# A Mamba and FFN kernel on eight cores: kinds of steps and places of all stages laid out anew

## The chip, the cores and the metric

The kernel runs on the 8 cores of one Trainium2 chip. The batch of 32 rows is split, 4 rows a core, and the cores don't talk to each other. The time is that of the slowest core in device microseconds (us). Half a per cent is 2.46 us.

## The reference

For each batch row (512 tokens, 256 features) a layernorm gives `xn`, and the result is `x + attn(xn) + ffn(xn)`:

```python
xz = layernorm(xn) @ W_in;  xi, z = split(xz)          # 512 inner features each
xc = silu(causal_conv4(xi) + conv_b)
dt_lo, B, C = split(xc @ W_xp)                          # 16 states
delta = softplus(dt_lo @ W_dt + dt_bias)
h_t = h_{t-1} * exp(delta_t * A) + (delta_t * xc_t) * B_t     # per feature and state
y_t = sum_n h_t[n] * C_t[n];   y = (y + xc * D_skip) * silu(z)
attn = y @ W_out + xn
ffn  = (silu(xn @ Wg) * (xn @ Wu)) @ Wd                 # hidden 768, int weights / 127
```

## The kernel before

**Tiling.** Features lie on the 128 partitions, the 512 tokens along the free dimension. A batch row has 4 tiles of 128 inner features (CT), and each tile has 16 states, taken in 8 pairs. One pair of one tile is a **step**: 32 steps a row, 128 in all, numbered 0 to 127 (step 8 is row 0, tile 1, pair 0).

**A step** has five parts:
- ScalarE writes the decays, exp(delta * A), for the two states (`decays`, L922 to L945, the writes L941).
- The **drive**, (delta * u) times B, is one multiplication of 128 x 1024 values: by VectorE (`drives`, L1107) or by GpSimd (`pool_drive`, L1246).
- VectorE runs the **scan** (L1137) over decays and drive into `h`, a ring of 8 buffers.
- GpSimd **weighs** `h` with C (L1233), one step at a time, or two neighbouring steps in one instruction where they are `joined`.
- TensorE adds the weighed `h` into `y_du` in PSUM by transposes (`add_step`, L725).

**Kinds of steps.** STEP_KINDS has a letter for each step. `d`: VectorE writes the drive to the one PSUM buffer `drive`, so it waits until the last `d` step's scan has read it; the decays go to a ring of 4 SBUF buffers. `s`: VectorE writes the drive into `h`, the decays go to the one PSUM tile `decay_p`. `p`: the same, but GpSimd writes the drive. ScalarE may write `decay_p` only when the scan of the last `s` or `p` step is done (L930).

**Stages.** All else is stages of a row. STATS, RSTD, NORM, VAR, XN, XN2, SUM are the layernorms; LN, LN2 turn the normalised tokens; XI i, Z i are the products with W_in; TAP 3i to 3i+2 are the three taps of the convolution of tile i on VectorE, each adding to what the one before wrote; XSILU, XP (x @ W_xp), SPREAD (B and C of the first two pairs, spread over the partitions by TensorE and copied to BC by ScalarE), DT i (delta), DU i (delta times u, on GpSimd), DUP i (ScalarE's copy of DU i to PSUM, where VectorE's drives of the tile read it, L891), DIRECT i (u times D_skip), YGATE i (y times silu(z)), TURN i, GATE, FFNSILU, UP, DOWN, OUT. The other pairs of B and C come to BC by DMA from `rows_out`.

**The order is written out by hand.** Each stage has in FIRST_PLAN to LAST_PLAN (one for each row) a number for each engine (TensorE, ScalarE, VectorE, GpSimd): the step of its row at which that engine issues it, where it may be negative, so that a row's first stages run among the steps of the row before. `stages_of` (L283) sorts by it. DRIVE_SPOTS has for each step where its drive is issued: 8 means right after scan (or weighing) 8, 8.5 right ahead of 9. Each engine works its queue strictly in that order, and semaphores hold what depends on another engine. Two TensorE result banks (`BANKS`) serve all stages in turn; `banks_of` assigns them from the order. SyncE's queue is not laid out in these tables.

## Time and profile before

| | |
|---|---|
| median of 3 runs | 492.58 us (492.55 to 494.19) |
| profiled execution | 490.62 us, slowest core's span 488.5 us |
| spans of the cores | 483.9 to 488.5 us |
| VectorE busy on the slowest core | 456.9 us |
| TensorE, GpSimd, ScalarE busy | 455.5, 427.1, 363.6 us |

Times within the execution count from the start of the slowest core's span. The view of groups tells how much there is of a kind of instruction; the timeline shows each with its start and duration, and in brackets the idle time before it and what ended that. The timeline names tiles and not steps; which step an instruction is follows from its place in the order that the tables give.

### The profile page before, as it was taken

What the parts mean: (1) busy time and instruction counts of PE and PEld (TensorE: products, weight loads), DVE (VectorE), ACT (ScalarE), POOL (GpSimd) and SP (SyncE); (2) the same over time, 40 slices, a digit from 0 to 9 for tenths busy, and PEclk for the clock granted to TensorE, in tenths of its full rate; (3) what the DMA queues carried; (4) which work ended last, traced back from release to release, by engine and by line L of the source; (5) the groups of instructions that cost most, each with busy time, mean ns of one, the idle gap of its engine ahead of it and who ended that gap; (6) DMA issues with size and microseconds to landing.
All of it is one profiled execution on the core that took longest, in us unless ns stands there. A gap on an engine that the chain in (4) does not pass through costs nothing.

```text
span 488.5 us, 6314 instructions; the slowest of 8 cores (483.9 to 488.5 us)
## 1 busy us (share of the span) xinstructions
PE 455.5 (93%) x2184; PEld 329.4 (67%) x2184; DVE 456.9 (94%) x364; ACT 363.6 (74%) x544; POOL 427.1 (87%) x187
## 2 busy tenths in 40 slices
...
GB/s 170 254 177 299 126 0 43 2 1 49 191 261 283 36 21 24 21 2 43 50 267 300 138 44 1 44 1 0 55 201 248 251 23 65 0 1 1 1 0 43
DMA packets 16799, 45.63 MB, mean 93 GB/s; under 512 B 1264, under 2 KB 11376, under 8 KB 12928
## 3 DMA queue, kind: packets, MB, share of 16 engines
...
## 4 chain that ended last, share of the span: by engine, by line
PE 45%; POOL 15%; DVE 14%; issue 10%; ACT 9%; DMA 5%; SPq 1%; DVEq 0%; ACTq 0%; POOLq 0%
PE y_du L725 13%; PE general L584 11%; POOL h L1233 11%; PE general L591 10%; DVE h L1137 8%; PE general L624 4%; DMA BC<-rows_out 3%; PE general L613 3%; DVE drive L1107 3%; POOL h L1246 3%; PE general L637 2%; ACT decay L941 2%; DMA W_in<-w_in 2%; ACT decay_p L941 2%; DVE CPRE L1024 1%
## 5 line engine op out<-in xcount | busy, mean ns | idle before, releaser
L1233 POOL TENSOR_TENSOR h<-h,BC 128x1024 f32<-128x1024 f32 (+1 forms) x114 | 297.1, 2625 | 37.1 <-ACT BC L865 18.2
L725 PEld LDWEIGHTS y_du<-eye,h 128*128 128x128 f32 x1024 | 133.0, 154 | 46.3 <-issue 26.4
L725 PE MATMUL y_du<-eye,h 128*128 128x128 f32 x1024 | 148.7, 300 | 11.6 <-POOL h L1233 7.8
L1137 DVE TENSOR_TENSOR_SCAN h<-decay,drive 128x1024 f32<-128x1024 f32 x65 | 147.9, 2276 | 1.0 <-issue 0.2
L1137 DVE TENSOR_TENSOR_SCAN h<-decay_p,h 128x1024 f32<-128x1024 f32 x61 | 138.7, 2274 | 2.7 <-issue 2.0
L941 ACT ACTIVATE decay_p<-DELTA,negA 128x511 f32<-128x511 f32 x122 | 79.1, 680 | 46.4 <-DVE h L1137 46.2
L941 ACT ACTIVATE decay<-DELTA,negA 128x511 f32<-128x511 f32 x134 | 88.2, 710 | 1.1 <-DVE h L1137 1.1
L1107 DVE TENSOR_TENSOR drive<-y_du,BC 128x1024 f32<-128x1024 f32 x65 | 79.4, 1221 | 2.5 <-ACT y_du L891 1.5
L751 ACT ACT_TABLE_LOAD x45 | 57.7, 1283 | 2.5 <-PEq L1314 1.7
L1246 POOL TENSOR_TENSOR h<-YGT,BC 128x1024 f32<-128x1024 f32 x24 | 56.9, 2369 | 0.0
L584 PE MATMUL general<-XNT,W_g 128*128 128x512 f32 x96 | 52.5, 681 | 4.0 <-ACT Z L744 2.8
L584 PE MATMUL general<-XNT,W_u 128*128 128x512 f32 x96 | 52.8, 692 | 0.9 <-DVE HG L1040 0.9
L591 PE MATMUL general<-W_d,HG 128*128 128x256 f32 x192 | 49.3, 412 | 0.6 <-DVE HG L1040 0.6
L1246 POOL TENSOR_TENSOR h<-XC,BC 128x1024 f32<-128x1024 f32 x20 | 47.4, 2368 | 0.0
L591 PEld LDWEIGHTS general<-W_d,HG 128*128 128x128 f32 x192 | 38.8, 208 | 6.8 <-issue 1.4
L624 PE MATMUL general<-W_in,XHT 128*128 128x128 f32 x256 | 35.6, 301 | 2.0 <-DVE CPRE L1024 1.2
L624 PEld LDWEIGHTS general<-W_in,XHT 128*128 128x128 f32 x256 | 34.1, 215 | 4.4 <-issue 4.3
L1024 DVE SCALAR_TENSOR_TENSOR CPRE<-general,vecs,CPRE 128x511 f32<-128x511 f32 (+2 forms) x39 | 28.8, 744 | 6.7 <-ACT CPRE L808 5.8
L591 PE MATMUL general<-W_out,YGT 128*128 128x256 f32 x128 | 34.5, 422 | 0.2 <-ACT YGT L918 0.2
L584 PEld LDWEIGHTS general<-XNT,W_u 128*128 128x128 f32 x96 | 19.8, 219 | 21.9 <-issue 19.6
L584 PEld LDWEIGHTS general<-XNT,W_g 128*128 128x128 f32 x96 | 18.9, 215 | 22.4 <-issue 15.1
L613 PE MATMUL general<-XHT,W_in 128*128 128x512 f32 x56 | 30.0, 676 | 2.8 <-issue 1.4
...
## 6 DMA issues: line engine op xcount, KB each, us to landing
...
```

What stands on the lines that cost most here:

```text
L584: last = pe.matmul(bank[0:w.shape[-1], :], w, moving(c), start=(c == 0), stop=(c == tiles - 1))
L591: last = pe.matmul(bank[:, t * D:(t + 1) * D], moving(c)[:, (2 * half + t) * P:(2 * half + t + 1) * P], weight(c), start=(start and c == t ...
L613: last = pe.matmul(bank[:, :], W_in[:, c, i * P:(i + 1) * P], XHT[:, c, :], start=(c == 0), stop=(c == KD - 1))
L624: last = pe.matmul(bank[:, t * P:(t + 1) * P], XHT[:, c, t * P:(t + 1) * P], W_in[:, c, DI + i * P:DI + (i + 1) * P], start=(c == 0), stop ...
L725: last = pe.matmul(yT[:, t * P:(t + 1) * P], h[:, (STEPS * b + s) % H_RING, j, t * P:(t + 1) * P], eye[:, :], is_transpose=True, start=(pa ...
L751: act.preload_act_table_set(needed)
L941: last = nc.scalar.activation(place[:, j, 1:L], DELTA[:, tile, 1:L], ACT.Exp, scale=negA[:, tile, n:n + 1])
L1024: nc.vector.scalar_tensor_tensor(out=CPRE[:, i, j:L], in0=bank[:, 0:L - j], scalar=taps[:, i, K - 1 - j:K - j], in1=CPRE[:, i, j:L], op0=A ...
L1107: nc.vector.tensor_tensor(made, du_from.to_broadcast([P, 2, L]), b_from, ALU.mult).then_inc(drive_made, 1)
L1137: nc.vector.tensor_tensor_scan(h[:, g % H_RING, :, :].rearrange("p a b -> p (a b)"), decayed.rearrange("p a b -> p (a b)"), driven.rearran ...
L1233: nc.gpsimd.tensor_tensor(hs, hs, BC[:, n + 1 - steps:n + 1, 2:2 + states, :], ALU.mult).then_inc(weighted, steps)
L1246: nc.gpsimd.tensor_tensor(h[:, g % H_RING, :, :], du(tile).to_broadcast([P, 2, L]), BC[:, n, 0:2, :], ALU.mult).then_inc(pool_drive_made, 1)
```

## The change

The tables are replaced, and the order of waits ahead of some instructions; no instruction's work changes but for who makes a drive and which weighings are joined. The kinds and places of drives:

```diff
 STEP_KINDS = [
-    ["ddddddsd", "ddpdpsdp", "pdpdppds", "sdpdpdpd"],
-    ["pdpdsspd", "dpddpdsp", "dpddpddd", "ddpdpdpd"],
-    ["dsdsppdp", "dpddpdpd", "ppdpdddp", "pdsdpdpd"],
-    ["dpsdpdsd", "psdpdpds", "dsdppdpd", "sdpdpdsd"],
+    ["ddddddpd", "ddpdpddp", "pdpdppdp", "sdsdpdpd"],
+    ["pdpddspd", "dpddpddp", "ppddpddd", "ddpdpdpd"],
+    ["sdsdppdp", "dspdsdpd", "ppdpdsdp", "pdpdpdpd"],
+    ["dpsdpdsd", "pddpdpds", "dsdppdpd", "sdpdpdsd"],
 ]
 DRIVE_SPOTS = [
-    [[-1, 0.5, 1, 2.5, 3.5, 4.5, 5, 6], [7.5, 8.5, 6.5, 10, 8.5, 12.5, 12.5, 11.5], [13, 15.5, 15, 17.5, 16.5, 18.5, 21.5, 21.5], [23, 23, 21, 26, 26.5, 27.5, 27.5, 29.5]],
+    [[-1, 0, 1.5, 2.5, 3, 4.5, 4, 6], [7, 8, 4.5, 10, 6.5, 12.5, 13.5, 11.5], [13.5, 15.5, 15, 18.5, 15, 17, 20, 17], [23, 23, 23.5, 25, 24, 28, 25.5, 29]],
...
 WEIGH_JOINED = [
-    ["....j..j", "......j.", ".......j", "........"],
-    ["j......j", ".......j", ".j.j....", ".......j"],
-    ["...j.j.j", ".j.....j", ".......j", "...j...j"],
-    [".......j", ".j.j....", ".....j..", ".j.j...."],
+    ["....j..j", ".....j..", ".......j", "......j."],
+    ["j.....j.", "..j.j..j", ".j......", ".......j"],
+    ["...j..j.", "......j.", ".....j.j", "....j..j"],
+    ["........", "j.j.....", ".j......", ".j.j...."],
 ]
```

A mark counts only where it isn't on the last pair of a tile; so 14 weighings are joined before and 18 after. `p` steps: 44 and 46. After has 6, 23, 48, 74 and 90 in addition, and 26, 73 and 76 no more.

Of the four plans, which change in nearly every number, these entries of the first row are spoken of below (TensorE, ScalarE, VectorE, GpSimd):

```diff
-    ("XI", 0): (-92.8, -77.2, None, None), ...  ("XI", 2): (-90.3, -58.7, None, None),
+    ("XI", 0): (-100.2, -72.3, None, None), ... ("XI", 2): (-94.8, -66.3, None, None),
-    ("DIRECT", 0): (None, -44.6, None, None), ("DIRECT", 1): (None, 3.2, None, None),
+    ("DIRECT", 0): (None, -34.5, None, None), ("DIRECT", 1): (None, 3.9, None, None),
-    ("DU", 1): (None, None, None, 0.3), ("DU", 2): (None, None, None, 2), ("DUP", 0): (None, 2.7, None, None),
+    ("DU", 1): (None, None, None, -3.7), ("DU", 2): (None, None, None, 9.4), ("DUP", 0): (None, 3, None, None),
-    ("SPREAD", 0): (-71.2, 1.75, None, None), ... ("SOFT", 0): (None, -37.6, None, None),
+    ("SPREAD", 0): (-71.8, 0.45, None, None), ... ("SOFT", 0): (None, -37.2, None, None),
-    ("XP", 1): (-79.4, -37.1, None, None), ... ("UP", 2): (24.7, None, 26.4, None),
+    ("XP", 1): (-81.1, -38.5, None, None), ... ("UP", 2): (24, None, 26.7, None),
```

And as orders in the queues, which follow from the tables (E n are ScalarE's decays of step n, D and S VectorE's drive and scan, W and PD GpSimd's weighing and drive, A TensorE's add; .1 is the stage of row 1):

```
ScalarE   before  XSILU3 SOFT XP1 DT0 DT1 E0 E1 SPREAD0 E2 SPREAD1 SPREAD2 DUP0 LN0 E3 DIRECT1 SPREAD3
          after   XSILU3 XP1 SOFT DIRECT0 DT0 DT1 E0 SPREAD0 E1 E2 SPREAD1 SPREAD2 E3 DUP0 LN0 DIRECT1 SPREAD3
GpSimd    before  W0 DU1 W1 W2 DU2 W3 W5+4 W6 RSTD.1 PD10
          after   DU1 W0 W1 W2 W3 PD6 PD10 W5+4 RSTD.1 W6 PD12
ScalarE   before  E14 LN2_1.1 GATE3 E15 XI0.1 XI1.1
          after   E14 LN2_0.1 SUM0.1 E15 GATE3 LN2_1.1 DUP2 XI0.1 E16 XI1.1
VectorE   before  S19 S20 S21 D22 D23 S22 S23 D24 D25 S24
          after   S19 S20 D22 S21 S22 S23 D24 D25 D26 S24
GpSimd    before  W29 PD32 W30 W31 PD34 W33+32 W34 DU1.1 PD38 W35 W36
          after   W29 PD32 PD34 W31+30 W33+32 W34 DU1.1 W35 W36 PD38
VectorE   before  S46 D48 S47 TAP0.2 .. TAP5.2 S48 TAP6.2 .. TAP11.2 YGATE1.1 D50 S49
          after   D46 S46 S47 TAP0.2 .. TAP5.2 S48 TAP6.2 .. TAP11.2 S49 YGATE1.1 D50
TensorE   before  A44 XI0.2 XI1.2 A45 XI2.2 A46 XI3.2 A47
          after   A43 LN2_1.2 XI0.2 XI1.2 A44 XI2.2 XI3.2 A45 A46 A47
VectorE   before  D86 S86 S87 D89 UP0.2 S88     ... S95 D96 S96 S97
          after   D86 S85 S86 S87 D89 S88 S89 UP0.2 ... S95 D96 S96 D98 S97
ScalarE   before  E95 DT2.3 E96 DIRECT1.3 TURN2.2 DUP0.3 E97
          after   E95 E96 DUP0.3 E97 DT2.3 TURN2.2
```

In the code the waits change places only, as in the decays (the same in XI, XP, DT, DUP, OUT and in GpSimd's drives):

```diff
             def decays(b, s):
...
-                if pair == 0:
-                    wait_drained(act, "DT", tile, b)
                 use_set(EXP_SET)
...
                         act.wait_ge(scanned, ring_steps[n - DECAY_RING] + 1)
+                if pair == 0:
+                    wait_drained(act, "DT", tile, b)
```

## Rows read from the trace of the kernel before

**Rows 1.** Part 1 of the page: each engine's busy us, share, instructions.
```profile
PE 455.5 (93%) x2184; PEld 329.4 (67%) x2184; DVE 456.9 (94%) x364; ACT 363.6 (74%) x544; POOL 427.1 (87%) x187
```

**Rows 2.** The view of the cores: the two dies.
```profile
die 0 (median of its cores): 487.7 us, clock 0.866
die 1 (median of its cores): 485.9 us, clock 0.977
```

**Rows 3.** Stretches of the slowest core: busy us, granted clock, DMA share, GB/s.
```profile
100.00:150.00 50.00, 50.00 (x238) 35.70 (x237) 47.64 (x32) 43.00 (x57) 46.51 (x22) 0.81 0.48 141
200.00:250.00 50.00, 48.42 (x225) 32.77 (x225) 48.73 (x40) 40.10 (x52) 40.29 (x16) 0.83 0.20 58
```

**Rows 4.** Groups by line and shape of VectorE and GpSimd: xcount, busy us, mean ns.
```profile
L1137 DVE TENSOR_TENSOR_SCAN h<-decay,drive 128x1024 f32<-128x1024 f32 x65 | 147.9, 2276 | 1.0 <-issue 0.2
...
L1107 DVE TENSOR_TENSOR drive<-y_du,BC 128x1024 f32<-128x1024 f32 x65 | 79.4, 1221 | 2.5 <-ACT y_du L891 1.5 <-DMA BC<-rows_out 0.3
...
L1233 POOL TENSOR_TENSOR h<-h,BC 128x1024 f32<-128x1024 f32 x99 | 232.6, 2368 | 25.7 <-ACT BC L865 18.2 <-DVE h L1137 7.4
L1233 POOL TENSOR_TENSOR h<-h,BC 128x2048 f32<-128x2048 f32 x14 | 63.5, 4542 | 11.5 <-DVE h L1137 8.6 <-issue 2.9
```

**Rows 5.** Timeline of VectorE, 60.5 to 70 us: start, duration; steps 8 to 11.
```profile
61.19 2.29 DVE L1137 TENSOR_TENSOR_SCAN h<-decay,drive 128x1024 f32<-128x1024 f32 x1
63.51 1.23 DVE L1107 TENSOR_TENSOR drive<-y_du,BC 128x1024 f32<-128x1024 f32 x1
64.78 2.29 DVE L1137 TENSOR_TENSOR_SCAN h<-decay,drive 128x1024 f32<-128x1024 f32 x1
66.98 2.26 DVE L1137 TENSOR_TENSOR_SCAN h<-decay_p,h 128x1024 f32<-128x1024 f32 x1
69.16 1.21 DVE L1107 TENSOR_TENSOR drive<-y_du,BC 128x1024 f32<-128x1024 f32 x1
```

**Rows 6.** Timeline of VectorE, 0 to 70 us: two free taps of row 0.
```profile
17.80 0.74 DVE L1024 SCALAR_TENSOR_TENSOR CPRE<-general,vecs,CPRE 128x509 f32<-128x509 f32 x1
18.46 0.74 DVE L1024 SCALAR_TENSOR_TENSOR CPRE<-drive,vecs,CPRE 128x510 f32<-128x510 f32 x1
```

**Rows 7.** Scans 20 and 21: VectorE's wait; ScalarE's decays; all waits of its kind.
```profile
108.97 2.29 DVE L1137 TENSOR_TENSOR_SCAN h<-decay_p,h 128x1024 f32<-128x1024 f32 x1 [1.42 <-issue]
...
107.58 1.30 ACT L941 ACTIVATE decay_p<-DELTA,negA 128x511 f32<-128x511 f32 x2 [1.44 <-DVE h L1137]
...
DVE h L1137 <- issue: 2.2, 4, 1.4
```

**Rows 8.** Timelines around the taps of row 1: ScalarE's XI 0, VectorE's scan 15.
```profile
83.48 0.78 ACT L808 ACTIVATE CPRE<-general,vecs 128x512 f32<-128x512 f32 x1 [0.96 <-PE general L613]
...
82.60 2.29 DVE L1137 TENSOR_TENSOR_SCAN h<-decay_p,h 128x1024 f32<-128x1024 f32 x1 [0.36 <-ACT decay_p L941]
84.81 3.73 DVE L1024 SCALAR_TENSOR_TENSOR CPRE<-general,vecs,CPRE 128x511 f32<-128x511 f32 x5
```

**Rows 9.** Timeline of VectorE: waits at UP 2, tap 9 of row 2, drive 96.
```profile
130.56 0.69 DVE L1040 TENSOR_TENSOR HG<-general,HG 128x512 f32<-128x512 f32 x1 [0.65 <-PE general L584]
...
208.96 2.32 DVE L1024 SCALAR_TENSOR_TENSOR CPRE<-general,vecs,CPRE 128x511 f32<-128x511 f32 x3 [0.68 <-ACT CPRE L808]
...
374.48 1.23 DVE L1107 TENSOR_TENSOR drive<-y_du,BC 128x1024 f32<-128x1024 f32 x1 [0.72 <-ACT y_du L891]
```

**Rows 10.** The start: ScalarE's DUP 0 and VectorE's drive 2.
```profile
36.10 0.60 ACT L891 ACTIVATE y_du<-XC 128x512 f32<-128x512 f32 x1
...
36.82 1.23 DVE L1107 TENSOR_TENSOR drive<-y_du,BC 128x1024 f32<-128x1024 f32 x1 [0.73 <-ACT y_du L891]
```

**Rows 11.** GpSimd: weighing 4 and 5, drive 38; VectorE's scan 38.
```profile
51.57 4.55 POOL L1233 TENSOR_TENSOR h<-h,BC 128x2048 f32<-128x2048 f32 x1 [2.54 <-issue]
...
161.00 2.36 POOL L1246 TENSOR_TENSOR h<-XC,BC 128x1024 f32<-128x1024 f32 x1
...
168.25 2.28 DVE L1137 TENSOR_TENSOR_SCAN h<-decay_p,h 128x1024 f32<-128x1024 f32 x1
```

More of the change, by code:

```diff
@@ L65 @@
-    ("OUT", 2): (34.6, None, 37.5, None), ("OUT", 3): (36.3, None, 39.3, None),
-    ("WARM", 0): (-100.2, None, None, None), ("DUP", 0): (None, 2.7, None, None), ("DUP", 1): (None, 9, None, None),
-    ("DUP", 2): (None, 16.5, None, None), ("DUP", 3): (None, 23.9, None, None),
-    ("INTS", 0): (None, None, -14.6, None), ("SPREAD", 0): (-71.2, 1.75, None, None),
-    ("SPREAD", 1): (-67.8, 2, None, None), ("SPREAD", 2): (-66.6, 2.2, None, None),
-    ("SPREAD", 3): (-56.5, 3.2, None, None), ("SOFT", 0): (None, -37.6, None, None),
@@ new lines @@
+    ("OUT", 0): (32.3, None, None, None), ("OUT", 1): (34.3, None, None, None), ("OUT", 2): (34.6, None, 39.8, None),
+    ("OUT", 3): (35.2, None, 40, None), ("WARM", 0): (-109.5, None, None, None), ("DUP", 0): (None, 3, None, None),
+    ("DUP", 1): (None, 9, None, None), ("DUP", 2): (None, 15.6, None, None), ("DUP", 3): (None, 22.6, None, None),
+    ("INTS", 0): (None, None, -12, None), ("SPREAD", 0): (-71.8, 0.45, None, None),
+    ("SPREAD", 1): (-66.2, 2, None, None), ("SPREAD", 2): (-62.5, 2.2, None, None),
@@ new lines @@
+    ("SPREAD", 3): (-47.6, 3.9, None, None), ("SOFT", 0): (None, -37.2, None, None),
+    ("XSILU", 1): (None, -51.7, None, None), ("XSILU", 2): (None, -47.5, None, None),
+    ("XSILU", 3): (None, -39, None, None), ("WARM", 1): (-87.2, None, None, None),
+    ("WARM", 2): (-77.9, None, None, None), ("TAP", 0): (None, None, -60.2, None),
+    ("TAP", 1): (None, None, -56.3, None), ("TAP", 2): (None, None, -41.9, None),
+    ("TAP", 3): (None, None, -54.5, None), ("TAP", 4): (None, None, -52.2, None),
```

207 lines of the change are left out of this document (102 added, 105 removed), and 89 rows, old and new, of tables (DRIVE_SPOTS, FIRST_PLAN, LAST_PLAN, SECOND_PLAN).

## The prediction

> **What bounds the kernel now.** I read the page first. VectorE is busy 456.9 of 488.5 us, GpSimd 427.1, TensorE 455.5, ScalarE 363.6 [rows 1]. Two engines look full, so the busy shares don't decide it. The view of the cores shows that the die whose TensorE clock was granted at 0.866 is only 1.8 us longer than the die at 0.977 [rows 2]: 13% more TensorE clock buys 0.4%, so TensorE isn't the main bound. The stretches show it full (50.0 of 50 us) on the slow die in 100 to 150 us, with VectorE at 47.6 there, so it is a second bound in places [rows 3]. In the groups of instructions the scans take 2.28 us and VectorE's own drives 1.22 us each [rows 4]; there are 128 and 84 of them, 394 of its 457 us. Last I read VectorE's timeline instruction by instruction, with the steps of the code beside it: from the drive of step 2 (36.82) to the end of scan 127 (477.05) it runs nearly without a gap, and what is idle are a dozen waits. VectorE's queue is the critical path there; a microsecond taken out of it counts unless another engine steps in.
>
> **How long a place in that queue takes.** Durations don't answer it, since neighbours overlap; ends do. The scan that needs nothing of its neighbour ends 2.17 us after the one before (67.07 to 69.24), the scan whose drive stands right ahead of it 2.33 us after that drive's end (64.74 to 67.07); a drive of its own takes 1.13 us if free (69.24 to 70.37) and 1.26 us if it waits for the scan right ahead (63.48 to 64.74) [rows 5]. Two free taps start 0.66 us apart, three dependent ones 0.785 apart ((2.32 - 0.75)/2) [rows 6, 9]. So "further from what they depend on" is worth 0.13 to 0.16 us a pair.
> The Trainium skill (VectorE: DVE Perf Modes, "The DRAIN you can't avoid" and its rules for authors) says that a semaphore between chained VectorE operations costs nothing extra and that only the count of operations is to be lowered. The rows above differ, and the measurement decides. By that rule part 2 below is 0 and the forecast 0.2 us lower.
>
> **Part 1: two drives fewer on VectorE.** GpSimd drives 46 steps, before 44 (it gains 6, 23, 48, 74, 90 and gives back 26, 73, 76), so VectorE has 82 in place of 84: 2 x 1.13 = -2.26 us. GpSimd gets 2 x 2.33 us more and saves 4 times about 0.15 us, as 18 in place of 14 weighings are joined (4.54 against two of 2.37, less the 0.05 that neighbours overlap) [rows 4]: +4 us on a queue that in 200 to 250 alone idled 9.7 us [rows 3].
>
> **Part 2: adjacency.** I counted, in the order that the tables give, the places where an instruction needs the one right before it. Drive then its scan: 27 before, 31 after; scan then a drive that waits for its PSUM buffer: 24, 23; tap then tap: 25, 23. Sum 4 x 0.15 - 0.13 - 2 x 0.125 = +0.2 us. In number nothing is won by this; parts 1 and 2 give -2.1 us.
>
> **Part 3: the waits of VectorE, one by one.**
> - Scan 21 waits 1.42 us: scans 20 and 21 both take their decays from the one PSUM tile, ScalarE writes those of 21 only after scan 20 (107.58, 1.30 long), and nothing stands between [rows 7]. After, drive 22 stands there: -1.1. Steps 46 and 47 (0.30 idle, one of the four such waits, 2.2 us in all [rows 7]) come apart, but 87 and 88 now have one drive between them and lose as much: 0.
> - Drive 96 waits 0.72 us for the copy DUP 0 of the last row [rows 9]. DIRECT 1 and TURN 2 no longer stand ahead of that copy on ScalarE, 1.3 us: -0.7.
> - Tap 9 of row 2 waits 0.68 us for ScalarE's CPRE [rows 9], which waits for TensorE. After, the products XI 2 and 3 stand ahead of the step sum they were mixed with: -0.7, bounds 0 and -0.7.
> - Scans 14 (0.18, another of the four) and 15 (0.36 [rows 8]) wait as ScalarE is late. LN2 1 and GATE 3 leave the place ahead of the decays of 15, so these waits go; but the first tap needs XI 0, which needs LN2 1 and a product behind it. Before, XI 0 ended at 84.26 and the tap began at 84.81 behind scan 15 [rows 8]. After, XI 0 has GATE 3, LN2 1 and DUP 2 behind the decays of 15. The stall moves to the tap: 0, bounds -0.5 and +1.
> - Drive 4 waits 0.3 us for BC [rows 4]: its rows leave ScalarE sooner, as SOFT's table load now stands behind XP: -0.3. OUT 3 of row 0 and scan 24 wait under 0.3 us each; OUT 3 stands a step later: -0.3 together.
> - UP 2 of row 0 waits 0.65 us for TensorE [rows 9], in the stretch where that is full. VectorE will be there 2 us sooner while TensorE is not. +0.5, bounds 0 and +2.
> Sum -2.6 us.
>
> **Part 4: the start.** DUP 0 stands behind the decays of step 3 where before it stood ahead of them (1.30 us for such a pair [rows 7]). It ended at 36.70 and drive 2 began at 36.82 [rows 10]. SPREAD 0 now stands ahead of the decays of 1, so SPREAD 2 needn't wait for TensorE, which gives back about 0.4: drive 2 at 37.7, +0.9, bounds +0.3 and +1.3. GpSimd's DU 1 now stands ahead of its first weighing and waits for DIRECT 1, which keeps its time (38.3); the weighings 0 to 3 follow without the 2.54 us of idle that GpSimd had at 51.57 [rows 11], and its drive 6 ends at about 51.9, when scan 6 wants it (51.8). So the first of the new GpSimd drives is hidden by 0.1 us.
>
> **Part 5: GpSimd's margins.** I added GpSimd's queue from 40.2 on (2.32 a weighing or drive, 4.50 a joined one, 1.25 a DU, 1.6 a RSTD) against VectorE's. It is full until past 200 us, and its drives 32, 38 and 48 end 0.8, 0.5 and 0.3 us before their scans want them. Before, drive 38 ended at 163.36 for a scan at 168.25 [rows 11]: 4.9 us of cover are gone, since two weighings now stand ahead of it and it is itself later. Such margins, and some 300 places newly laid, will open waits that I can't name: I put them at +0.8 us, between 0 (all margins hold) and +4 (each of the dozen places waits as long as before).
>
> The moved waits ahead of an instruction change only which is looked at first: 0, bounds +-0.3. From drive 125 on both queues stand as before, and so does the tail.
>
> **Sum.** -2.1 - 2.6 + 0.9 + 0.8 = -3.0 us on the profiled execution (490.62 us, span 488.5): 487.6. The median of the runs is 492.58, so the forecast is 489.6 us.
>
> **Rivals.**
> - All margins hold (parts 1 to 4 without the 0.8, and UP 2 at no cost, tap 0 at its better end): -2.1 - 3.6 + 0.9 = -4.8, 487.8. For it: each wait of over 0.3 us has its predecessor moved. Against: GpSimd full for 160 us. Chance 0.2.
> - TensorE sets the pace on the slow die. It is full in 100 to 150 us [rows 3]; what VectorE gains there it waits for at UP, OUT and taps. Then parts 1 and 3 count only outside these, about half: -0.5 x 4.7 + 0.9 + 0.5 = -1.0, 491.6. Against: 1.8 us between the dies. Chance 0.25.
> - The two drives handed over gain nothing: a wait for GpSimd takes the 1.13 us back each, the rest of the gains stays: -0.7, 491.9. Chance 0.1.
> - GpSimd becomes the bound (other side). Place: scans 32, 38, 48. If its queue is late by x at the first weighing, as DU 1 waits there for ScalarE, VectorE loses x less 0.3. From x = 3.3 the change is no gain; at x = 5, which drive 6 would pass on to scan 6 too, 492.6 + 1.7 to +3 = 494.3 to 495.6. For it: no idle left to catch up before 200 us. Against: DIRECT 1 hardly moves. Chance 0.1, half of it over the bound for slower.
> - The forecast: 0.35, own range 488.5 to 490.8.
>
> **How the numbers follow.** Half a per cent, 2.46 us, is about what a measurement of this kernel tells from no change: faster is below 490.1, slower above 495.0. Faster: 0.2 of the first rival, 0.3 of the forecast's 0.35, 0.06 of TensorE's: 0.56. Slower: 0.06. The rest, 0.38, is the same. The range from 487.2 to 492.9 leaves out the better end of the first rival and the worse case.
>
> **What would show it.** Right: VectorE's count of drives 82, its busy time 2.4 us less, GpSimd's 4 more; scan 21 idle 0.3; drive 2 near 37.7; no wait for GpSimd at scans 6, 32, 38, 48 beyond a few tenths; TAP 0 of row 1 near 84.8, so that up to there nothing is won. Wrong: VectorE's idle between 40 and 477 us as large as before or larger, rows in which scans wait for GpSimd's drives, or UP and OUT that wait for TensorE by over 3 us in sum.

## Result and profile after

The kernel after took 489.85 us (median of 16 runs, 488.7 to 492.89) against 492.49 us (median of 16, 491.19 to 494.19) for the kernel before on the same chips. The ratio is 0.9953, 95% interval 0.9941 to 0.9965: 2.3 us gained, between 1.7 and 2.9. The forecast was 489.6 us. The medians put the gain just over the half per cent (2.46 us) that the prediction took as the bound of faster, the ratio just under it.

First the page of the kernel after, each engine's busy time [as rows 1]:

```profile
PE 454.7 (93%) x2184; PEld 327.1 (67%) x2184; DVE 454.5 (93%) x362; ACT 370.9 (76%) x549; POOL 430.7 (88%) x185
```

VectorE is 2.4 us shorter and has two instructions fewer, GpSimd is 3.6 us longer; both were forecast. ScalarE is 7.3 us longer, which I had not looked at. The groups of instructions say why (ScalarE's table loads, below them the drives on VectorE and the weighings, single and joined, and drives on GpSimd) [rows 4]:

```profile
L749 ACT ACT_TABLE_LOAD x50 | 64.2, 1283 | 2.5 <-PEq L1312 1.7
...
L1105 DVE TENSOR_TENSOR drive<-y_du,BC 128x1024 f32<-128x1024 f32 x66 | 80.5, 1219 | 2.3 <-ACT y_du L889 1.5
L1105 DVE TENSOR_TENSOR h<-y_du,BC 128x1024 f32<-128x1024 f32 x14 | 16.9, 1204 | 0.0
...
L1231 POOL TENSOR_TENSOR h<-h,BC 128x1024 f32<-128x1024 f32 x91 | 213.6, 2368 | 4.8 <-DVE h L1135 4.6
L1231 POOL TENSOR_TENSOR h<-h,BC 128x2048 f32<-128x2048 f32 x18 | 81.7, 4545 | 5.0 <-DVE h L1135 4.9
```

The kernel before had five loads fewer, and 5 x 1.283 = 6.4 of the 7.3 us are theirs:

```profile
L751 ACT ACT_TABLE_LOAD x45 | 57.7, 1283 | 2.5 <-PEq L1314 1.7
```

The view of the cores [rows 2] of the kernel after:

```profile
die 0 (median of its cores): 486.7 us, clock 0.869
die 1 (median of its cores): 483.8 us, clock 0.954
```

Then VectorE's timeline step by step, the mean of the 8 cores of each profiled execution, in us:

| | before | after |
|---|---|---|
| drive 0 begins | 28.86 | 29.15 |
| drive 2 begins | 36.89 | 37.93 |
| tap 0 of row 1 begins | 84.87 | 85.58 |
| scan 63 ends | 261.02 | 259.46 |
| scan 127 ends | 475.96 | 474.94 |
| drive 2 to scan 127 | 439.07 | 437.00 |
| of it VectorE's waits | 6.34 | 6.41 |
| from scan 127 to the span's end | 10.70 | 10.34 |

Here a wait is what an instruction begins later than its place in the queue allows, by the pitches of the prediction. The queue itself became 2.1 us shorter; the waits stayed. From drive 0 on the sum is +0.75 (start), -2.07 and -0.36 (tail) = -1.7 us, at the weak edge of the runs' interval; the moment of drive 0 scatters by up to 2.7 us between the cores of one execution (27.95 to 30.64 us before).

**The same by granted clock.** The means hide one thing. Between drive 2 and tap 0 of row 1 every core of the kernel before had a TensorE clock of 0.91 or more, and six of the eight cores of the kernel after 0.75 to 0.79. The view of stretches, 30 to 85 us (busy us of TensorE, weight loads, VectorE, ScalarE, GpSimd; then clock, DMA share, GB/s), for before, then for cores 3 and 7 of after; below it core 7's taps 0 to 5 of row 1, ahead of which there is no wait:

```profile
30.00:85.00 55.00, 42.82 (x231) 30.13 (x230) 52.90 (x41) 52.21 (x85) 44.93 (x20) 0.94 0.38 134
30.00:85.00 55.00, 48.36 (x225) 34.20 (x224) 51.24 (x39) 52.28 (x85) 44.17 (x20) 0.75 0.37 128
30.00:85.00 55.00, 41.85 (x241) 29.07 (x241) 52.73 (x42) 53.60 (x89) 47.40 (x21) 1.00 0.34 125
...
82.56 4.51 DVE L1022 SCALAR_TENSOR_TENSOR CPRE<-general,vecs,CPRE 128x511 f32<-128x511 f32 x6
```

So cores of like clock have to be compared. Drive 2 to scan 127 in us, by the mean clock of the core (the waits by the pitches that both traces show, which gives 0.1 to 0.2 us less than above):

| granted clock | before | its waits | after | its waits |
|---|---|---|---|---|
| 0.86 to 0.87 | 440.2 | 7.2 | 438.3 | 7.6 |
| 0.93 | | | 436.9 | 6.3 |
| 0.97 to 0.99 | 438.0 | 5.0 | 434.5 | 3.8 |

Below, the low clock is the first row and the high clock the last. The change is worth 1.9 us at the low clock and 3.5 us at the high one. Whole spans say the same in many more executions: at 0.855 to 0.885 their mean is 489.0 us before (171 spans in 81 executions) and 487.0 after (50 in 16), from 0.965 up it is 486.1 (220) and 482.6 (36). The time is that of the slowest core, which had under 0.9 in 14 of the 16 executions after, so it gets the smaller gain.

**Which waits went and which came.** Gone, by cores' mean: scan 21 1.12 of 1.52, scans 14 and 15 0.94, drive 96 0.69, tap 9 of row 2 0.65, scans 47 and 68 0.8, UP 2 of rows 0 and 2 0.49, tap 3 of row 3 0.24, OUT 3 0.18, small ones 0.2: 5.3 us. New: scan 87 1.02, tap 0 of row 1 0.81, scan 13 0.53, scan 78 0.46, scan 48 0.45, scan 65 0.45, scan 88 0.4, UP 5 of row 2 0.29, scan 98 0.24, YGATE 0 0.17, scan 24 0.16 more, small ones 0.3: 5.3 us. Those at scans 13, 48 and 98, tap 0 and UP 5 are nothing, or under 0.1, on the two cores that were granted 0.98 and more; on the four at 0.87 they are 0.82, 0.57, 0.46, 1.17 and 0.58 us. In the timeline of VectorE of the kernel after (drive 2; scan 13; tap 0 of row 1; scan 21; scan 48; scan 87):

```profile
37.96 1.23 DVE L1105 TENSOR_TENSOR drive<-y_du,BC 128x1024 f32<-128x1024 f32 x1 [1.55 <-ACT y_du L889]
...
77.79 2.29 DVE L1135 TENSOR_TENSOR_SCAN h<-decay,drive 128x1024 f32<-128x1024 f32 x1 [1.07 <-issue]
...
87.23 2.32 DVE L1022 SCALAR_TENSOR_TENSOR CPRE<-general,vecs,CPRE 128x511 f32<-128x511 f32 x3 [1.38 <-ACT CPRE L806]
...
111.70 2.29 DVE L1135 TENSOR_TENSOR_SCAN h<-decay_p,h 128x1024 f32<-128x1024 f32 x1 [0.30 <-issue]
...
203.95 2.29 DVE L1135 TENSOR_TENSOR_SCAN h<-decay_p,h 128x1024 f32<-128x1024 f32 x1 [0.34 <-POOL h L1244]
...
343.97 2.29 DVE L1135 TENSOR_TENSOR_SCAN h<-decay_p,h 128x1024 f32<-128x1024 f32 x1 [1.08 <-POOL h L1244]
```

Scan 21 idles 0.30 in place of 1.42 us [rows 7]. The last row says that scan 87 was released by GpSimd. GpSimd's and ScalarE's timelines of the same kernel say otherwise (drive 87; then ScalarE from TURN 1 to the decays of 87):

```profile
329.21 2.37 POOL L1244 TENSOR_TENSOR h<-YGT,BC 128x1024 f32<-128x1024 f32 x1
...
336.61 0.59 ACT L742 ACTIVATE YGT<-general 128x512 f32<-128x512 f32 x1
337.21 1.28 ACT L749 ACT_TABLE_LOAD   x1
338.51 2.77 ACT L910 ACTIVATE HG<-HG 128x3072 f32<-128x3072 f32 x1
341.29 1.28 ACT L749 ACT_TABLE_LOAD   x1
342.58 1.30 ACT L939 ACTIVATE decay_p<-DELTA,negA 128x511 f32<-128x511 f32 x2
```

GpSimd's drive ended at 331.6, the decays at 343.88, the scan began at 343.97. It waited for ScalarE, which had 5.3 us of SiLU with its two loads ahead of them. The theory for the experiments: the new waits are ScalarE's lateness. The rivals: TensorE holds them, or GpSimd does. What the clock does to five of them already speaks for TensorE there.

### The profile page after: what moved, and what is told of

Its sections match the earlier page's. It is cut to its first block, busy times and chain, and to the rows that moved or that the text cites. A ratio compares the mean times of both kernels' runs of the same rounds, so it can differ in the third digit from the quotient of the medians.

```text
span 487.4 us, 6320 instructions; the slowest of 8 cores (481.0 to 487.4 us)
## 1 busy us (share of the span) xinstructions
PE 454.7 (93%) x2184; PEld 327.1 (67%) x2184; DVE 454.5 (93%) x362; ACT 370.9 (76%) x549; POOL 430.7 (88%) x185
## 4 chain that ended last, share of the span: by engine, by line
POOL 34%; PE 31%; issue 13%; DVE 11%; ACT 8%; DMA 2%; POOLq 0%; DVEq 0%; ACTq 0%; SPq 0%
POOL h L1231 23%; POOL h L1244 8%; PE general L582 7%; DVE h L1135 7%; PE y_du L723 6%; PE general L589 6%; DVE drive L1105 3%; ACT L749 3%; PE general L611 2%; PE general L622 2%; ACT decay L939 2%; PE general L635 2%; PE y_du L703 2%; DMA BC<-rows_out 2%; ACT decay_p L939 1%
## 5 line engine op out<-in xcount | busy, mean ns | idle before, releaser
L723 PEld LDWEIGHTS y_du<-eye,h 128*128 128x128 f32 x1024 | 129.9, 152 | 44.5 <-issue 22.1
L723 PE MATMUL y_du<-eye,h 128*128 128x128 f32 x1024 | 146.1, 296 | 13.8 <-POOL h L1231 11.4
L1135 DVE TENSOR_TENSOR_SCAN h<-decay,drive 128x1024 f32<-128x1024 f32 x66 | 150.2, 2276 | 2.3 <-issue 1.4
L1135 DVE TENSOR_TENSOR_SCAN h<-decay_p,h 128x1024 f32<-128x1024 f32 x60 | 136.4, 2274 | 2.8 <-POOL h L1244 1.4
L939 ACT ACTIVATE decay_p<-DELTA,negA 128x511 f32<-128x511 f32 x120 | 77.8, 681 | 34.1 <-DVE h L1135 33.7
L939 ACT ACTIVATE decay<-DELTA,negA 128x511 f32<-128x511 f32 x136 | 89.7, 711 | 0.7 <-DVE h L1135 0.6
L1244 POOL TENSOR_TENSOR h<-YGT,BC 128x1024 f32<-128x1024 f32 x26 | 61.4, 2370 | 0.0
L582 PE MATMUL general<-XNT,W_u 128*128 128x512 f32 x96 | 51.3, 667 | 3.5 <-DVE HG L1038 3.3
L582 PE MATMUL general<-XNT,W_g 128*128 128x512 f32 x96 | 51.3, 672 | 1.0 <-ACT XN L742 1.0
L589 PE MATMUL general<-W_d,HG 128*128 128x256 f32 x192 | 51.0, 422 | 1.1 <-ACT YGT L742 0.9
```

Of the source, the lines that this page charges most:

```text
L582: last = pe.matmul(bank[0:w.shape[-1], :], w, moving(c), start=(c == 0), stop=(c == tiles - 1))
L589: last = pe.matmul(bank[:, t * D:(t + 1) * D], moving(c)[:, (2 * half + t) * P:(2 * half + t + 1) * P], weight(c), start=(start and c == t ...
L723: last = pe.matmul(yT[:, t * P:(t + 1) * P], h[:, (STEPS * b + s) % H_RING, j, t * P:(t + 1) * P], eye[:, :], is_transpose=True, start=(pa ...
L939: last = nc.scalar.activation(place[:, j, 1:L], DELTA[:, tile, 1:L], ACT.Exp, scale=negA[:, tile, n:n + 1])
L1135: nc.vector.tensor_tensor_scan(h[:, g % H_RING, :, :].rearrange("p a b -> p (a b)"), decayed.rearrange("p a b -> p (a b)"), driven.rearran ...
L1244: nc.gpsimd.tensor_tensor(h[:, g % H_RING, :, :], du(tile).to_broadcast([P, 2, L]), BC[:, n, 0:2, :], ALU.mult).then_inc(pool_drive_made, 1)
```

## Experiments

All ratios are to the kernel before, run on the same chip. "Queue" is drive 2 to scan 127 as a mean over the cores (after: 437.0 us, of it 6.4 us of waits).

### The start: dup_early

```diff
-("DUP", 0): (None, 3, None, None)
+("DUP", 0): (None, 2.7, None, None)      # first row's plan, in the kernel after
```

> The changed kernel, but ScalarE's copy DUP 0 of the first row stands ahead of the decays of step 3 again. Theory (ScalarE's queue is the bound of the first 85 us): drive 2 comes about 1.0 us sooner (37.9 to 36.9 us on the mean core), but scan 13 and tap 0 of row 1 wait for ScalarE as late as before, so their starts (77.8 and 87.2 us on the slowest core) stay within 0.3 us, the wait ahead of them grows by what was gained, and the time stays as that of the changed kernel (0.9953 of before). Rival (part 4 of the prediction: the start is on the path): the 0.9 us stays to the end, 0.9934 of before.

Measured 490.00 us, ratio 0.9948 (0.9931 to 0.9964): as after. Drive 2 began at 36.92, 1.0 us sooner, and scan 6 (VectorE's timeline) then waited for GpSimd's drive 6, 0.95 us on the slowest core, 1.17 us in the mean:

```profile
52.64 2.29 DVE L1135 TENSOR_TENSOR_SCAN h<-decay_p,h 128x1024 f32<-128x1024 f32 x1 [0.95 <-POOL h L1244]
```

Scan 12 ended at 75.18 (after 75.12), tap 0 began at 85.54 (85.58). The time stayed as the theory had it, but the microsecond was lost at scan 6, and not at scan 13 or tap 0 where the theory looked for it. The start's loss costs nothing, since what it would win is taken back there. The margin of 0.1 us that the prediction gave GpSimd's drive 6 was real.

### Adjacency alone: taps_apart

```diff
 # taps of rows 1 and 2 on VectorE
-0 1 2 3 4 5 | 6 7 8 9 10 11
+0 1 3 2 4 5 | 6 7 9 8 10 11
```

> The changed kernel with the taps of rows 1 and 2 in the order 0 1 3 2 4 5 and 6 7 9 8 10 11 in place of 0 to 11: 8 pairs of neighbours fewer of which the second needs the first (77 to 69). Theory: each pair costs 0.125 us, so VectorE from drive 2 to scan 127 is 1.0 us shorter (437.0 to 436.0 on the mean core) where ScalarE delivers tap 3's and 9's input in time, and free taps end 0.66 us apart, dependent ones 0.785. Rival (a semaphore between neighbours costs nothing): taps all the same distance apart, no change.

Measured 490.59 us, ratio 0.9965 (0.9946 to 0.9984). The pitches held: on core 0 the free neighbours 3, 2 and 4 began 0.66 us apart (87.73, 88.39, 89.05), and tap 5, which needs tap 4, 0.78 us behind it (89.83). But tap 3 now needs XI 1 one tap sooner, and it wasn't there (VectorE's timeline of taps_apart: taps 0 and 1, then 3, 2, 4, 5; behind taps 6 and 7, taps 9, 8, 10, 11):

```profile
85.58 1.51 DVE L1022 SCALAR_TENSOR_TENSOR CPRE<-general,vecs,CPRE 128x511 f32<-128x511 f32 x2
87.73 2.85 DVE L1022 SCALAR_TENSOR_TENSOR CPRE<-general,vecs,CPRE 128x511 f32<-128x511 f32 x4 [0.64 <-ACT CPRE L806]
...
95.97 2.84 DVE L1022 SCALAR_TENSOR_TENSOR CPRE<-general,vecs,CPRE 128x511 f32<-128x511 f32 x4 [0.57 <-ACT CPRE L806]
```

Eight dependent pairs fewer, 1.1 us; waits 8.7 in place of 6.4 (tap 3 of both rows and tap 9 of row 1 have some 0.7 us each of them in the mean); queue 438.2, where the theory had 436.0. What the order won was less than what the taps taken too early then waited.

### Scan 21's wait alone: drive22_between

```diff
 # DRIVE_SPOTS of the kernel before, steps 16 to 23 of row 0
-[13, 15.5, 15, 17.5, 16.5, 18.5, 21.5, 21.5]
+[13, 15.5, 15, 17.5, 16.5, 18.5, 20.5, 21.5]
```

> The kernel before with one drive moved: drive 22 ahead of scan 21, not behind it. Theory: scan 21's wait falls from 1.42 to 0.30 us, as ScalarE writes its decays only after scan 20, and 1.1 us stay to the end: 0.9977 of before. Rival: the wait falls, but later waits take the 1.1 us back, and the end of scan 127 moves by under 0.3 us: 1.000.

Measured 492.39 us, ratio 1.0003 (0.9984 to 1.0022): no gain. VectorE's timeline shows scan 21 and then drive 24:

```profile
110.85 2.29 DVE L1137 TENSOR_TENSOR_SCAN h<-decay_p,h 128x1024 f32<-128x1024 f32 x1 [0.30 <-issue]
...
119.63 1.23 DVE L1107 TENSOR_TENSOR h<-y_du,BC 128x1024 f32<-128x1024 f32 x1 [1.00 <-ACT y_du L891]
```

Scan 21 won 1.12 us; drive 24 then waited 1.0 us (1.10 in the mean) for DUP 3, which ended at 119.52 behind the FFN's SiLU on ScalarE. In the kernel after DUP 3 stands ahead of that SiLU, and drive 24 waits for nothing. So by the timelines the 1.1 us of part 3 needed a second move that the prediction hadn't named; no run makes both moves alone.

### Two of the drives handed over: drives_6_23_back

```diff
-"ddddddpd", "ddpdpddp", "pdpdppdp"
+"ddddddsd", "ddpdpddp", "pdpdppds"      # after; drive 6 at 5, drive 23 at 21.5
```

> The changed kernel with the drives of steps 6 and 23 made by VectorE again (84 own drives, GpSimd 44). Theory: two places of 1.13 us come back into VectorE's queue, and those ahead of 85 us are hidden by ScalarE's lateness at scan 13 and tap 0 (drive 6), so only drive 23 counts: 1.1 us slower than the changed kernel, 0.9976 of before. Rival A (part 1 of the prediction, both count): 2.3 us, 1.000 of before. Rival B (they gain nothing): 0.9953.

Measured 490.99 us, ratio 0.9981 (0.9961 to 1.0002), near the theory's 0.9976. The profile doesn't bear out the theory's reason. Its mean queue is 437.8 us, 0.8 over after, and drive 2 to tap 0 of row 1 is 47.6 us in both; but all its cores were granted 0.917 and more, and four of after's 0.87. Cores of like clock show this:

- Drive 6, from drive 2 to tap 0: where the stretch had 0.91 and more, 47.34 us in place of 46.1 to 46.6, so it counts about a microsecond. Where it had 0.75, 49.33 in place of 49.27: there tap 0 waits anyhow, and drive 6 counts nothing.
- Drive 23: from the end of scan 21 to that of scan 23 it is 5.49 us, in the kernel after 4.36, and scan 24 then waits 0.5 us more. Tap 0 to scan 63 is 174.9 us in place of 173.3 at clocks near 0.98.
- Both: the queue of the cores near 0.98 is 436.6 us, in the kernel after 434.5. Whole spans in all executions of the two kernels differ by 2.5 us from 0.965 up (485.1 against 482.6) and by 1.8 at 0.855 to 0.885 (488.7 against 487.0).

So at the high clock the two drives are worth 2.1 of their 2.26 us, as part 1 had it, and at the low clock one of them can be hidden by the wait at tap 0.

### TensorE lighter: tensor_light_before, tensor_light_after

```diff
 # GATE and UP
-... XNT[:, row % 2, c, :], KD)
+... XNT[:, row % 2, c, :], 1)
 # DOWN
-range(HT // 2 * late, HT // 2 * (late + 1))
+range(HT // 2 * late, HT // 2 * late + 1)
```

> The kernel before with TensorE made lighter: each GATE and UP product sums only the first of its K tiles, each half of a DOWN product only the first of its tiles, so a part of the FFN's products is left out; every step keeps its place. It tells how much of VectorE's 6.3 us of waits between drive 2 and scan 127 (mean of the cores) is TensorE's. Theory (TensorE delays only at UP, OUT and, through ScalarE, tap 9): those go, the cores at the low clock lose their extra 2.3 us, drive 2 to scan 127 about 437.8 us in place of 439.1, and the time falls to about 490 to 491. Rival (TensorE sets the pace of whole stages): the time falls by over 4 us, to 488 or less.

> The same in the kernel after the change (the same part of the FFN's products left out). If the new waits at scan 13, tap 0 of row 1, scans 65, 78, 87 and 98 were TensorE's, they go and drive 2 to scan 127 falls from 437.0 to about 433.5 us, so that the distance to the lightened kernel before grows from 2 to over 4 us. If they are ScalarE's own (table loads and copies ahead of the decays, my theory), scans 65, 78 and 87 and most of tap 0 keep their waits (together about 2.7 us), drive 2 to scan 127 is about 436 us, the time 488 to 489, and the distance between the two lightened kernels stays 1.5 to 2.5 us.

These runs leave out a part of the FFN's products. Measured 490.85 us (0.9957, 0.9939 to 0.9975) and 491.85 us (0.9985, 0.9965 to 1.0005): the kernel before gained, as its theory said, and the kernel after *lost* 2 us from having less to do. For the kernel after neither the theory (488 to 489) nor the rival has this. The table by stretches, 350 to 480 us of core 7 (busy us of TensorE, weight loads, VectorE, ScalarE, GpSimd; then granted clock, DMA share, GB/s), for the kernel after:

```profile
350.00:480.00 130.00, 111.15 (x594) 82.16 (x592) 123.52 (x86) 76.63 (x110) 119.00 (x48) 0.99 0.22 75
```

and for tensor_light_after:

```profile
350.00:480.00 130.00, 102.08 (x488) 75.92 (x486) 127.41 (x86) 81.30 (x116) 124.98 (x51) 0.79 0.26 76
```

With 18% fewer matmuls TensorE idled 28 of 130 us in place of 19, and the clock granted to it fell from 0.99 to 0.79, so part of the stretch ran at the lower of its two levels. The y_du transposes took 310 ns in place of 277. Core 7 shows the largest fall; the mean of the 8 cores in this stretch is 0.86 in place of 0.955. In the profiled executions of the kernel before the same edit left it (0.90 and 0.91). At like clock the lightened kernel after needed no more than after: spans at 0.855 to 0.885 have a mean of 486.4 us (19) against 487.0 (50), so the 2 us are the lower clock's. Scan 98 then waited 1.7 us (0.24) and scan 37 1.05 (0): both stand behind a DT whose product, as I read it, came late. So this pair tests less than was meant. What it does tell: scans 65, 78, 87 and 88 kept their waits (0.45, 0.42, 0.93, 0.40) with a lighter TensorE, so these aren't TensorE's; tap 0 of row 1 fell from 0.81 to 0.22, and scan 48 and UP 5 to nothing, so these are, as the clock says too (part of tap 0's fall is the clock, high there on four cores and not two).

### ScalarE lighter: scalar_light_after

```diff
-nc.scalar.activation(HG[:, :, :], HG[:, :, :], ACT.Silu)
+nc.scalar.activation(HG[:, 0:1, :], HG[:, 0:1, :], ACT.Silu)      # and half of each SiLU of z
```

> The kernel after the change with ScalarE made lighter: the SiLU of the FFN's gates is taken of one of the six tiles of a row and that of each half of z of one of two, so a part of the activations is left out (about 13 us of ScalarE's 371, in 4 places of each row); table loads and places stay. Theory (the new waits are ScalarE's lateness): scan 13 0.5 to 0, tap 0 of row 1 0.8 to 0.3 or less, scan 87 1.0 to 0.2, scan 98 0.24 to 0; the waits fall from 6.4 to about 4 us, drive 2 to scan 127 from 437.0 to about 434.7 us and the time to 487.5 to 488.5. Rival (scan 87's wait is for GpSimd's drive, as the row of releasers names it, and the rest comes from TensorE): scan 87 still waits about 1 us, the waits stay over 5.5 us and the time within 0.5 us of 489.9.

This run leaves out a part of the SiLUs. Measured 489.14 us, ratio 0.9929 (0.9902 to 0.9956). Queue 434.9 us, waits 4.3; scans 13, 24 and 87 wait for nothing now. Tap 0 kept 0.9 us, where the theory had 0.3. Again the clock is in the mean: four cores were at 0.97 and more, where after had two. At like clock (near 0.98) the queue is 433.1 us in place of 434.5, 1.4 us less, and that is scans 24 and 87 (0.48 and 0.86 there, 0.48 and 1.02 in the mean). Scan 13's wait is not ScalarE's by this test: on the cores of low clock it went, and tap 0 waited up to 2.3 us in place of 1.5, so that drive 2 to tap 0 took 46.7 to 49.2 us there, as in the kernel after (46.9 to 49.3). The time is 0.2% below after, within its interval. So scans 24 and 87, 1.5 us, are ScalarE's, and the row that names GpSimd as the releaser of scan 87 names the wrong one.

### One wait exchanged for another: sums_behind_13

```diff
-("SUM", 2): (None, -19.7, None, None), ("SUM", 3): (None, -19.6, None, None)
+("SUM", 2): (None, -18.95, None, None), ("SUM", 3): (None, -18.9, None, None)      # row 1
```

> The kernel after the change with one thing moved: ScalarE's additions SUM 2 and SUM 3 of row 1 (0.6 us each) stand behind the decays of step 13 instead of ahead of them. Theory (ScalarE is late at scan 13 and again at tap 0): scan 13's wait of 0.5 us goes, but LN2, XI 0 and so tap 0 need those sums, so tap 0 waits that much longer (0.8 to about 1.3 us) and drive 2 to scan 127 stays at 437.0 +-0.3: time as after. Rival (the wait at scan 13 is a loss by itself): the time falls by 0.5 us and tap 0 keeps its 0.8.

Measured 490.14 us, ratio 0.9951 (0.9938 to 0.9964). Scan 13's wait went, tap 0's rose from 0.81 to 1.57, queue 437.45. The two waits are one lateness, seen at two places, and the kernel after has it only where TensorE's clock was low.

### SiLUs together: silu_next_to_silu

```diff
-("GATE", 5): (17.3, 21.7, None, None), ("FFNSILU", 0): (None, 22.9, None, None)
+("GATE", 5): (17.3, 20.5, None, None), ("FFNSILU", 0): (None, 20.6, None, None)      # row 2
```

> The kernel after the change with one thing moved on ScalarE: GATE 5 and FFNSILU of row 2 stand ahead of the decays of step 85, right behind XSILU 0 of row 3, instead of behind TURN 1 right ahead of the decays of step 87. Two SiLUs then share one table: 48 table loads in place of 50. Theory (scan 87 waits since its decays stand behind TURN 1, a table load, FFNSILU and another table load): scan 87's wait falls from 1.0 to 0.2 us or less, nothing else changes, time 0.8 us less than after, about 489.1. Rival (it waits for GpSimd's drive 87, the releaser that the profile names): the wait stays at 1.0 us and so does the time.

Measured 493.27 us, ratio 1.0014 (0.9992 to 1.0037): 3 us slower than after. Scan 87's wait went from 1.02 to 0, which settles that it was ScalarE's, as only ScalarE's order changed. Scan 88's rose from 0.40 to 3.85. In the timelines of silu_next_to_silu, ScalarE (Z 2, TURN 1, decays of 87, DUP 3, DIRECT 0 of row 3), TensorE (XP 0; the last add before DIRECT 0) and VectorE (scan 88):

```profile
339.26 0.57 ACT L742 ACTIVATE XN<-general 128x512 f32<-128x512 f32 x1
339.74 0.58 ACT L742 ACTIVATE YGT<-general 128x512 f32<-128x512 f32 x1
340.51 1.30 ACT L939 ACTIVATE decay_p<-DELTA,negA 128x511 f32<-128x511 f32 x2 [0.19 <-DVE h L1135]
341.75 0.58 ACT L889 ACTIVATE y_du<-YGT 128x512 f32<-128x512 f32 x1
348.45 0.72 ACT L899 ACTIVATE direct<-XC,vecs 128x512 f32<-128x512 f32 x1 [6.12 <-PE y_du L723]
...
339.93 3.21 PE L635 MATMUL general<-XC,W_x 128*128 128x512 f32 x4 [3.13 <-issue]
...
347.13 1.23 PE L723 MATMUL y_du<-eye,h 128*128 128x128 f32 x8
...
350.94 2.29 DVE L1135 TENSOR_TENSOR_SCAN h<-decay_p,h 128x1024 f32<-128x1024 f32 x1 [4.98 <-issue]
```

The SiLU pushed the drain of Z 2 from 336.7 (after) to 339.83. Z 2 lies in one of the two result banks, and XP 0 wants that bank: TensorE stood for 3.13 us and began XP 0 at 339.93. Everything behind it came late, the adds up to step 84 too; DIRECT 0 waits for these, and the decays of 88 are queued behind DIRECT 0.

The Trainium skill (ScalarE: Activation LUTs, "Table sets: the hidden batching unit") has the rule to batch activation calls by set. This edit follows it: two loads, 2.6 us of ScalarE, saved. The loads went as the rule says (48 in place of 50), and the kernel lost 3 us: here ScalarE also empties the banks that TensorE fills, and a drain made 3.1 us later cost more than the two loads.

### All of them: waits_out

```diff
 # beside the edit above, in the kernel after
 FFNSILU row 0: 23.8 -> 24      DT 2 row 2: 0.7 -> 1      SUM 2 row 3: -18.1 -> -17.95     DT 3 row 3: 1.8 -> 2
 drive 95: 30.5 -> 30           GpSimd's drive 48: 14 -> 13
 GATE 3 row 0 (11.4, 15.1) -> (13.9, 18.2)                LN2 1 row 1: ScalarE -16.9 -> -17.2
```

> The kernel after the change with its new waits taken out one by one by order alone: the move of silu_next_to_silu; FFNSILU of row 0 behind the decays of step 24 (scan 24, 0.48 us); DT 2 of row 2 behind the decays of 65, next to DT 3 (scan 65, 0.45); SUM 2 of row 3 behind the decays of 78 (scan 78, 0.46); DT 3 of row 3 behind the decays of 98 (scan 98, 0.24); drive 95 ahead of UP 5 of row 2 (0.29); GpSimd's drive 48 ahead of weighing 46 (0.45); and on TensorE LN2 1 of row 1 right behind LN2 0 with GATE 3 of row 0 put behind XI 3, so that XI 0 ends some 2 us sooner (tap 0 of row 1, 0.8). Theory (these waits are what the change lost, each by its own predecessor): VectorE's waits fall from 6.4 to about 2.5 us, drive 2 to scan 127 from 437.0 to about 433.3 and the time to 486 to 487, ratio to before about 0.988. Rival (VectorE is as fast as TensorE and GpSimd let it be, and a wait that is taken out opens again further on): waits over 5 us, time over 489.

Measured 499.40 us, ratio 1.0150 (1.0122 to 1.0177). The rival is right, and by more than it said. All the named waits shrank (scan 13, tap 0, scans 24, 48, 65, 78, 98, UP 5: from 3.7 us together to 0.5), and four new ones opened: tap 9 of row 1 3.68, scan 25 2.57, scan 88 3.39 (the move of the section before), scan 99 2.26. Waits 14.25 us, queue 444.7. ScalarE and VectorE at two of them (GATE 3's and XI 3's drains; tap 9; then the decays of 24, the SiLU, XP 1, the decays of 25; scan 25):

```profile
98.00 0.60 ACT L742 ACTIVATE HG<-general 128x512 f32<-128x512 f32 x1 [3.43 <-PE general L582]
98.50 0.77 ACT L806 ACTIVATE CPRE<-general,vecs 128x512 f32<-128x512 f32 x1
...
99.30 2.32 DVE L1022 SCALAR_TENSOR_TENSOR CPRE<-general,vecs,CPRE 128x511 f32<-128x511 f32 x3 [3.79 <-ACT CPRE L806]
...
120.67 1.31 ACT L939 ACTIVATE decay_p<-DELTA,negA 128x511 f32<-128x511 f32 x2 [3.06 <-DVE h L1135]
...
123.28 2.77 ACT L910 ACTIVATE HG<-HG 128x3072 f32<-128x3072 f32 x1
...
127.85 1.33 ACT L939 ACTIVATE decay<-DELTA,negA 128x511 f32<-128x511 f32 x2
...
129.27 2.29 DVE L1135 TENSOR_TENSOR_SCAN h<-decay,drive 128x1024 f32<-128x1024 f32 x1 [2.48 <-issue]
```

GATE 3's drain, moved with its product, stood ahead of XI 3's, whose product had ended at 94.4, 4 us sooner. And the decays of 24 need `decay_p` from scan 23, so ScalarE idled 3.06 us ahead of them and did the SiLU only then.

### With an earlier start: waits_out_early_start

waits_out with DUP 0 as in dup_early.

> waits_out with the copy DUP 0 of row 0 ahead of the decays of step 3 again (as in dup_early, where it won 1.0 us at drive 2 and lost 1.2 at scan 6), and GpSimd's drive 6 ahead of its weighing 4, so that it ends 2.3 us sooner. Theory (the start counts where nothing behind it takes it back, and tap 0's chain now has room): drive 2 at 36.9, scan 6 waits nothing, scan 13 waits up to 1 us for its decays behind XN2 and the SUMs: time 0.3 to 1 us less than waits_out. Rival (ScalarE and TensorE up to tap 0 set the pace whatever VectorE does before): tap 0 of row 1 at the same time as in waits_out, and the same time in all.

Measured 499.32 us, ratio 1.0137 (1.0095 to 1.0179). Drive 2 began 0.9 us sooner than in waits_out; scan 6 waited 1.11 us and tap 0 began no sooner (84.42 against 83.89). The move of drive 6 did nothing, as weighing 4 is joined to 5 and the drive already stood right behind weighing 3; so this run repeats dup_early and doesn't test an earlier drive 6. The theory's 0.3 to 1 us didn't come.

### A second layout: waits_out_by_banks

```diff
 # in the kernel after: of waits_out the moves of DT 2, drive 95, drive 48, LN2 1, and
 GATE 3 row 0: (11.4, 15.1) -> (13.9, 19)      FFNSILU row 2: 22.9 -> 23      DIRECT 0 row 3: -8.8 -> -7.9
```

> The kernel after the change with those moves of waits_out that lost nothing there, and two laid anew so that no PSUM bank is drained later and no table load moves in front of decays that are due: drive 95 ahead of UP 5 of row 2, GpSimd's drive 48 ahead of weighing 46, DT 2 of row 2 next to DT 3 (as before in waits_out); GATE 3 of row 0 behind XI 3 on TensorE, its drain now behind the decays of 19 and so behind XI 3's; FFNSILU of row 2 behind the decays of 87 (where ScalarE has 6.7 us until scan 87 frees the decays of 88) with Z 3 of row 3 ahead of DIRECT 0, and DIRECT 0 behind the decays of 88. Theory (a stage may be moved on ScalarE only into a stretch that holds it with its loads, and with it every drain keeps its time): scan 48, 65, tap 0 of row 1, UP 5 lose their waits (0.45, 0.45, 0.8, 0.3), tap 9 of row 1 waits under 0.3 us, scan 87 goes from 1.0 to 0 and scan 88 from 0.4 to at most 0.9; drive 2 to scan 127 from 437.0 to 434.5 us, time 487 to 488, ratio to before 0.989 to 0.992. Rival (ScalarE and TensorE have no room anywhere in these stretches, each wait opens again one or two steps on): waits over 6 us and the time within 0.7 us of after, 489.9, or worse.

Measured 493.84 us, ratio 1.0030 (1.0007 to 1.0054), 4 us slower than after. Tap 0 waits 0.11, tap 9, scans 48, 65, 87 and UP 5 nothing. Opened: YGATE 1 1.08, scan 21 1.97 in place of 0.40, drive 89 1.75, scan 88 1.98, scan 98 1.64. Waits 11.2 us, queue 441.7. For the SiLU I had counted 6.7 us free behind the decays of 87. The timelines (VectorE's scan 85; ScalarE's decays of 87 and SiLU; VectorE's drive 89) show the error:

```profile
340.33 2.28 DVE L1135 TENSOR_TENSOR_SCAN h<-decay_p,h 128x1024 f32<-128x1024 f32 x1
...
342.65 1.30 ACT L939 ACTIVATE decay_p<-DELTA,negA 128x511 f32<-128x511 f32 x2 [3.56 <-DVE h L1135]
343.96 1.28 ACT L749 ACT_TABLE_LOAD   x1
345.26 2.77 ACT L910 ACTIVATE HG<-HG 128x3072 f32<-128x3072 f32 x1
...
348.61 1.23 DVE L1105 TENSOR_TENSOR drive<-y_du,BC 128x1024 f32<-128x1024 f32 x1 [1.65 <-ACT y_du L889]
```

The decays of 87 can't begin before scan 85 has left `decay_p`; ScalarE stood for 3.56 us, just the stretch that the SiLU fills in the kernel after. The SiLU's 5.3 us then pushed DUP 3 and Z 3. Neither layout beats the kernel after.

## Why the prediction was right, and where it wasn't

The time (489.6 against 489.85) and the sign are right; the step on unseen waits is not, and at the low clock most of what it missed is TensorE's.

- **Part 1, two drives: right.** 82 drives on VectorE, its busy time 2.4 us less, GpSimd's 3.6 more. By drives_6_23_back drives 6 and 23 count 2.1 of 2.26 us at the high clock; at the low one drive 6 can count nothing.
- **Part 2, adjacency: the pitches are right** (taps_apart: 0.66 and 0.78 us), and parts 1 and 2 together, -2.1, are the whole gain of the queue in the mean of the cores, -2.07. The rule of the Trainium skill (VectorE: DVE Perf Modes, "The DRAIN you can't avoid"), by which a semaphore between chained operations costs nothing extra, isn't borne out by these 0.12 us between a tap that waits for its neighbour and one that doesn't. In the sum of this change the two differ by 0.2 us, which its times can't tell.
- **Part 3, the waits named: nearly right**, -2.6 forecast and -3.1 measured. Scan 21, drive 96 and tap 9 gave 1.12, 0.69 and 0.65 us, 88 took what 47 gave, tap 0 (0.81) took most of what scans 14 and 15 gave (0.94). UP 2 won 0.4 in place of costing 0.5, OUT 3 went but scan 24 waits 0.16 more. For scan 21 the account was too short: drive22_between shows that the drive between the scans wins nothing while DUP 3 stands behind the SiLU.
- **Part 4, the start: right**, drive 2 begins 1.04 us later against +0.9 (0.75 of it since drive 0), and GpSimd's drive 6 is covered by so little that one microsecond uncovers it (dup_early).
- **Part 5, the unseen waits: the step that failed.** It had +0.8. Measured in the mean of the cores are 3.9 us of waits that no part names, less 0.8 of unnamed ones that went (scan 68, tap 3, small ones): +3.1, inside the bound of +4 and four times the value. They are of two kinds. Scans 65, 78 and 87 wait at the high clock too (2.2 us; less scan 68, +1.8); of these scan 87 is ScalarE's (scalar_light_after, silu_next_to_silu), 65 went with one move on ScalarE in waits_out_by_banks, and 78 stays open. ScalarE's five more table loads, 6.4 us, could be counted in the plans and weren't; which of the waits they make no run here tells. Scans 13, 48 and 98 and UP 5 wait only where TensorE runs at the low clock, and so does the named tap 0. I looked for them in GpSimd's margins; one was there (scan 48, a margin of 0.3 forecast), and it too went with a lighter TensorE; 32 and 38 held.
- **What bounds the kernel: too short.** The prediction took the 1.8 us between the dies as a sign that TensorE isn't the bound. It held for the kernel before. In the kernel after VectorE comes sooner, and TensorE's low clock costs its queue 3.8 us (438.3 against 434.5) where before it cost 2.2 (440.2 against 438.0).
- **Why the time agreed nevertheless.** From drive 2 to scan 127 the forecast has -2.1 - 2.6 + 0.8 = -3.9 us. Measured are -3.5 at the high clock, -1.9 at the low one and -2.07 in the mean. The tail gave back 0.36 that the forecast didn't have. The profiled executions have 1.7 us of gain from drive 0 on, and understate it, as TensorE's clock was high ahead of tap 0 on all cores of the one and on two of the other. The runs have 2.3 (1.7 to 2.9), the forecast had 3.0. That the medians lie 2.64 us apart, and so near the forecast, is partly luck.
- **The rivals.** All margins hold (-4.8): no. TensorE sets the pace on the slow die (-1.0): in part, and it is the nearest to what failed; it had half of parts 1 and 3 lost there, and at the low clock the queue won 1.9 of the forecast's 3.9 us. The two drives gain nothing (-0.7): no at the high clock, for drive 6 yes at the low one. GpSimd as the bound: no.
- **Not tried alone:** the waits that only change places ahead of an instruction (forecast 0).
